# The first MLP chunk's x1 transposed on VectorE instead of TensorE

**Trace summary.** One profiled execution on the slowest core, in us unless ns is written; L12 is line 12 of the kernel. 1 busy time (PEld: TensorE's weight loads), 2 busy tenths in 40 slices (PEclk: granted clock), 3 DMA queues, 4 the chain that ended last, 5 costly groups with the idle time before them and its releaser, 6 DMA issues.

```text
span 1739.0 us, 23571 instructions
## 1 busy us (share of the span) xinstructions
PE 1728.5 (99%) x8004; PEld 1444.5 (83%) x8004; DVE 1257.1 (72%) x2413; ACT 510.8 (29%) x871; POOL 582.9 (34%) x596
## 2 busy tenths in 40 slices
PE   9999999999999999999999999999999999999998
PEld 7888888888888888888888888888888888888887
DVE  7777868676777868679876677667766776677673
ACT  4333333233333334234322222222222212221221
POOL 3646565463646565561221112111211121112110
PEclk9999999999999999999999999999999999999999
DMA  8525262543525262554012021202120212021201
GB/s 281 170 85 179 81 223 85 169 138 129 167 89 186 77 214 85 175 198 161 25 49 74 24 72 48 72 24 72 48 72 24 72 48 72 24 72 48 72 0 49
DMA packets 102482, 172.00 MB, mean 99 GB/s; under 512 B 7218, under 2 KB 31026, under 8 KB 102452
## 3 DMA queue, kind: packets, MB, share of 16 engines
q1 hardware_dynamic: 101444, 168.73, 29.2%
q0 software_dynamic: 432, 1.84, 0.3%
q10 hardware_dynamic: 576, 1.05, 0.2%
HBM read 121.25 MB, written 50.34 MB: 99 GB/s over the span
## 4 chain that ended last, share of the span: by engine, by line
PE 96%; DVE 2%; DMA 1%; issue 0%; ACT 0%; POOL 0%; SPq 0%; POOLq 0%
PE psum L493 41%; PE psum L1090 26%; PE psum L1104 26%; PE psum L528 2%; DMA stage<-xT_in 1%; PE psum L535 0%; DMA v_rows<-v 0%; DVE hid_lo L1235 0%; DVE w_below L256 0%; DVE w2t L258 0%; DVE bn L1245 0%; DVE stage L1241 0%; DMA v_prev<-v_rows 0%; DVE weights L978 0%; PE psum L603 0%
## 5 line engine op out<-in xcount | busy, mean ns | idle before, releaser
L1104 PE MATMUL psum<-w2t,hid_hi 128*128 128x512 f32 x1024 | 398.5, 389 | 0.9 <-DVE hid_lo L1235 0.9
L1090 PE MATMUL psum<-x1T_hi,weights 128*128 128x512 f32 x1024 | 398.9, 390 | 0.0
L1090 PE MATMUL psum<-x1T_lo,weights 128*128 128x512 f32 x1024 | 398.4, 389 | 0.0
L1104 PE MATMUL psum<-w2t,hid_lo 128*128 128x512 f32 x1024 | 398.4, 389 | 0.0
L1142 ACT ACTIVATE hid<-psum,b_col 128x512 f32<-128x512 f32 x256 | 176.6, 690 | 707.0 <-PE psum L1090 707.0
L1233 DVE CAST hid_hi<-hid 128x512 fp32r<-128x512 f32 x240 | 116.6, 486 | 237.4 <-ACT hid L1142 236.4
L1104 PEld LDWEIGHTS psum<-w2t,hid_hi 128*128 128x128 f32 x1024 | 192.2, 188 | 41.4 <-issue 1.5
L1090 PEld LDWEIGHTS psum<-x1T_lo,weights 128*128 128x128 f32 x1024 | 192.5, 188 | 40.0
L1090 PEld LDWEIGHTS psum<-x1T_hi,weights 128*128 128x128 f32 x1024 | 192.0, 188 | 40.1 <-DVE weights L258 0.4
L1104 PEld LDWEIGHTS psum<-w2t,hid_lo 128*128 128x128 f32 x1024 | 192.1, 188 | 39.8
L1177 POOL TENSOR_TENSOR var_eps<-mean_var,pool_const 128x1 f32<-128x1 f32 x64 | 21.8, 340 | 561.8 <-DVE mean_var L1249 561.8
(11 more groups left out here) (113 smaller groups left out, 2733.6 us busy)
## 6 DMA issues: line engine op xcount, KB each, us to landing
v_rows<-v SPq DMA_DIRECT2D x64, 256.0 KB, 2.8
v_prev<-v_rows SPq DMA_DIRECT2D x64, 256.0 KB, 2.6
v_next<-v_rows SPq DMA_DIRECT2D x64, 256.0 KB, 3.0
rows<-x_in SPq DMA_DIRECT2D x64, 256.0 KB, 4.1
x_scratch<-rows SPq DMA_DIRECT2D x64, 256.0 KB, 2.0
stage<-x_scratch SPq DMA_DIRECT2D x16, 1024.0 KB, 5.4
stage<-xT_in SPq DMA_DIRECT2D x30, 512.0 KB, 5.0
out<-stage SPq DMA_DIRECT2D x15, 1024.0 KB, 4.2
```

Of the source, the lines that this page charges most:

```text
L1090: mm = pe.matmul(main_ps[f % 2], w1t[:, d, f * P:(f + 1) * P], part[:, u, d, :], start=(d == 0 and part is x1T_hi), stop=(d == KD - 1 and ...
L1104: mm = pe.matmul(out_ps[t], part[:, f % 4, t * P:(t + 1) * P], w2t[:, f, :], start=(f == 0 and part is hid_hi), stop=(f == KF - 1 and part ...
```

**Timings so far.**

| what | us |
|---|---|
| median of 3 runs (1739.92 to 1740.31) | 1740.03 |
| the profiled execution's own time | 1740.77 |
| its span in the profile | 1739.0 |
| TensorE (PE) busy | 1728.5 (99%) |
| VectorE (DVE) busy | 1257.1 (72%) |
| ScalarE (ACT) busy | 510.8 (29%) |
| GpSimd (POOL) busy | 582.9 (34%) |

**Reference program.**

```python
A = softmax(mask(q @ k.T / sqrt(512)))
C = w0 * v_prev + w1 * v + w2 * v_next
att = A @ C - diag(A)[:, None] * (w2 * v_next)
x1 = layernorm(x + att)
h = gelu(x1 @ ternary(W1).T + b1)          # 512 -> 2048
out = layernorm(x1 + h @ ternary(W2).T + b2)
```

**Modification.** The load of the first x1 chunk is issued one iteration earlier. VectorE transposes it in sixteen instructions on 32x32 blocks, five at the end of iteration 5, four after iteration 6, three after iteration 7 and four after the residual of row tile 6, into the second half of the stage tile, which holds no live data then. ScalarE and VectorE make the high and low parts from there; ScalarE waits for all sixteen. TensorE's transposes of this chunk go. The load of the second chunk, into the same half, waits for the low parts.

```diff
+NQ = P // Q
+TURN_FIRST = {5: range(0, 5), 6: range(5, 9), 7: range(9, 12), 8: range(12, 16)}
...
+    x1T_first = stage[:, CT * D:].rearrange("p (k n) -> p k n", k=KD)
...
-                    if last and it == NT - 3:
+                    if last and it == NT - 4:
...
-                    first_chunk()
                 values(b, NT - 1)
...
                     for d in range(KD):
-                        act.wait_ge(t_full[d % 2], d // 2 + 1)
-                        act.copy(x1T_hi[:, 0, d, :], first_ps[d]).then_inc(t_hi_done, 1)
+                        act.wait_ge(turned_first, NQ * NQ)
+                        act.copy(x1T_hi[:, 0, d, :], x1T_first[:, d]).then_inc(t_hi_done, 1)
...
+            def turn_first(n):
+                if n == 0:
+                    dve.wait_ge(x1_loaded[0], 16)
+                g, r = n // NQ, n % NQ
+                dve.transpose(
+                    x1T_first[r * Q:(r + 1) * Q].rearrange("p k (t g i) -> p t k g i", g=NQ, i=Q)[:, :, :, g, :],
+                    x1[g * Q:(g + 1) * Q, 0].rearrange("p t (k r j) -> p t k r j", r=NQ, j=Q)[:, :, :, r, :]
+                ).then_inc(turned_first, 1)
...
                     if it in C_AT:
                         c_low(b, it)
+                    if last and it in TURN_FIRST:
+                        for n in TURN_FIRST[it]:
+                            turn_first(n)
                 row_scales(b, NT - 1)
                 probs_low(b, NT - 1)
                 normalize(b, NT - 3)
...
                 residual(b, NT - 2)
                 if last:
+                    for n in TURN_FIRST[NT]:
+                        turn_first(n)
                     thresholds()
                     ternary(dve, 0, 0)
                     for d in range(KD):
                         dve.wait_ge(t_hi_done, d + 1)
-                        dve.tensor_tensor(x1T_lo[:, 0, d, :], first_ps[d], x1T_hi[:, 0, d, :],
+                        dve.tensor_tensor(x1T_lo[:, 0, d, :], x1T_first[:, d], x1T_hi[:, 0, d, :],
                                           ALU.subtract).then_inc(x1T_ready[d % 2], 1)
...
-                if not first:
+                if first:
+                    for s in x1T_ready:
+                        sp.wait_ge(s, KD // 2)
+                else:
                     sp.wait_ge(out_stored[u], k * 16)
                 sp.dma_start(x1[:, u], x1_view[c]).then_inc(x1_loaded[u], 16)
```

More of the change, by code:

```diff
@@ L227, in build @@
         x1T = sb(mlp_stack, "x1T", [KD, CH])
-    first_ps = tr_ps + out_ps[2:4]
+    turned_first = sem("turned_first")
     t_full = sems("t_full", 2)
@@ L1129, in high @@
             def high(c, u, d):
-                act.wait_ge(t_full[d % 2], c * (KD // 2) + d // 2 + 1)
+                act.wait_ge(t_full[d % 2], d // 2 + 1)
                 act.copy(x1T_hi[:, u, d, :], tr_ps[d % 2]).then_inc(t_hi_done, 1)
```

**Forecast.** The prediction took TensorE as running without a gap, VectorE nearly as full, and VectorE's in-order work as delaying the MLP: 1740.0 + 8.1 late first matmul + 1.0 stalls = 1749.1 us, forecast 1749, between 1745 and 1752.

**Effect.** The edit cost 0.55% of the run time.

The changed kernel takes 1750.12 us (median of 4 runs, 1749.37 to 1750.86), beside 1739.97 us of the kernel before in the same comparison. The ratio from the runs is 1.0055, with a 95% interval of 1.0043 to 1.0068 (the two medians alone give 1.0058): 10 us slower.

The account below looks back on a forecast made before the run.

Parts of the forecast that it names:

- TensorE's 1.7 us only lengthen its wait: Before the first MLP matmul: removing sixteen matmul transposes frees 1.7 us of TensorE, which only lengthens its wait for VectorE.
- VectorE's new work, 11.4 us less 2.0 us of filled waits: Last batch, before the x1T_lo subtractions: sixteen transposes add 11.4 us, three filled waits absorb 2.0; last subtraction ends 9.4 us later.
- The stops of TensorE inside attention are the same delay met early: Attention iterations 6 and 7: late row maxima, probabilities and low halves delay TensorE earlier, but add no second delay.
- The first MLP matmul 8.1 us late: Start of the MLP: the first matmul needs all four subtractions, so it moves from 800.66 to about 808.8 us.
- 1.0 us of stalls for ternary weights behind that point: Opening MLP units: VectorE has lost its 1.2 us lead while still making ternary weights, so 1.0 us of stalls is added.
- The earlier load of x1 changes nothing: Load queue: the earlier load of x1 lies in an empty stretch and costs or gains nothing.

**Why the prediction was right, and where a term of it was wrong.**

The change made the kernel 10 us slower, because it moved work from TensorE, where it took 1.7 us, to VectorE, where it took 11.6 us. VectorE works through its program in order, and the low parts of x1, without which the MLP can't start, stand behind the transposes: in the changed kernel they began at 805.75 us, after the last transpose group at 800.93. With the transposes alone left out of the changed kernel it took 1739.61 us (kernel before 1740.53); with them alone added to the kernel before, 1750.24 us. So the cause is VectorE's occupation, and this is shown.

- **TensorE's 1.7 us only lengthen its wait: right.** With TensorE's transposes kept and VectorE's added, the first MLP matmul came at 82.76 us after a common mark in the last batch (TensorE's first transpose of probabilities there), and at 82.75 without TensorE's. The Trainium skill, page "VectorE: DVE Perf Modes", section "Rules for kernel authors", advises TensorE for a 128x128 transpose if the result may go to PSUM. The trace agrees for this chunk: sixteen 128x128 blocks took 1.7 us on TensorE and 11.6 us on VectorE.
- **VectorE's new work, 11.4 us less 2.0 us of filled waits: right within 0.3 us.** From the start of one transpose group to the next instruction (775.40 - 771.75, and so on) the four groups took 3.65 + 2.93 + 2.21 + 2.95 = 11.7 us. The three waits, of 0.64, 1.06 and 0.32 us before the change, disappeared, and with all sixteen in one place at the end, where they can't fill those waits, the first MLP matmul came just 2.0 us later still.
- **The stops of TensorE inside attention are the same delay met early: right.** In the changed kernel they were 2.8 and 1.0 us. When they were taken away by moving all sixteen transposes to the end, the kernel took 1752.70 us (12.2 over the kernel before in that comparison), where the changed kernel took 1750.12 (10.15 over it in its own).
- **The first MLP matmul 8.1 us late: a little small.** It was 8.6 us late: the transposes took 0.3 us more than forecast, and the first matmul started 0.1 us after the last low part, not at once. Of VectorE's lead over TensorE, 1.2 us before the change, 0.1 us was left: 11.7 - 2.0 - 1.1 = 8.6.
- **1.0 us of stalls for ternary weights behind that point: this is the term that failed.** The loss behind that point was 1.4 us, so the size was near, but by luck: the mechanism was another. After a stop of 4.4 us the granted clock of TensorE was 0.50, and its first seven MLP matmuls took 3.05 us instead of 1.59. At that pace the weights were in time: the changed kernel's single wait for them was 0.34 us, that before the change 0.40. In the profiled execution with this wait filled by dummy matmuls the clock stayed at 1.0, the waits for weights came to 0.36 and 0.35 us, and 0.3 us instead of 1.4 was lost behind the first MLP matmul. The profiled execution with the transposes only added to the kernel before had the clock at 1.0 there too, without any filling, and lost 0.3 us as well. So the low clock had 1.1 us of the 1.4, and what was left for the prediction's stalls was 0.3 us at most; that the filling is what kept the clock up is not shown. The Trainium skill, page "TensorE: Matmul & The Clock Gate", section "What's actually happening", says that a gate ahead of the array lets it run at 1.2 or at 2.4 GHz according to how busy it has been. The traces agree on the two levels: 0.50 behind the stop of 4.4 us, 1.0 with that stop filled, and 1.0 also behind an unfilled stop of 2.8 us.
- **The earlier load of x1 changes nothing: right.** It was kept when the transposes alone were left out, and the kernel then took 1739.61 us, beside 1740.53 of the kernel before.

The sum is then 8.6 + 1.4 = 10.0 us against the forecast 9.1, and 10.15 us between the timed medians.

**What to carry to other kernels.**

Before work is moved from a full engine to one that is busy for 72% of the whole span, count the idle time of the receiving engine between the new place and the instruction that the next stage waits for: here it was 2.0 us for 11.7 us of work. If the receiving engine stands in order ahead of a stage boundary, spreading the work over earlier places only spreads the stops; its gain is the idle time that it fills, and no more. When TensorE is made to wait, read the granted clock behind the stop as well, since the stop and the slower matmuls after it are two losses.

**What the runs showed of the hardware.**

Stops of TensorE of nearly the same length had different sequels. In the changed kernel the stop of 2.8 us in attention was followed by matmuls at the lower clock (these two windows, columns as above):

```profile
780.00:781.00 1.00, 1.00 (x7) 0.82 (x6) 0.97 (x2) 0.00 (x0) 1.00 (x1) 0.79 1.05 406
781.00:782.00 1.00, 1.00 (x4) 0.81 (x3) 1.00 (x2) 0.07 (x1) 0.92 (x2) 0.50 1.04 404
```

The drop came 1.3 us after TensorE had begun to work again, at 779.28. In the profile with dummy matmuls in the last wait, a stop of 2.8 us at the same place left the clock at 1.0, and TensorE then met a stop of 1.5 us at 792.19, the next iteration's probabilities, that the changed kernel lacks: there the slower matmuls had used up that time. So lost clock inside a delay that must be waited out anyway cost nothing, and only that behind the last stop was lost. In the profile with the transposes only added, the clock fell 0.2 us after the end of the 2.8 us stop in attention and stayed at 1.0 behind the last stop, also of 2.8 us. What decides between the two outcomes of a 2.8 us stop these runs don't show. The stop of 12.2 us, with all sixteen transposes at the end, cost no more behind it than that of 4.4 us in the changed kernel, 1.43 against 1.41 us.
